# A LoRA feed-forward block with routed experts: weight chunks in two transfers each, and an earlier transpose of half 1

**Profiler page.** How to read it: one execution, slowest core, us unless ns; L and a number is a source line. 1 busy time by engine, 2 the same in 40 slices (tenths; PEclk the granted TensorE clock), 3 DMA queues, 4 the chain that set the end, 5 groups by cost and what they waited for, 6 DMA issues and landing times.

```text
span 78.7 us, 1055 instructions
## 1 busy us (share of the span) xinstructions
PE 70.4 (89%) x374; PEld 59.4 (76%) x374; DVE 43.3 (55%) x119; ACT 33.6 (43%) x73; POOL 11.6 (15%) x15
## 2 busy tenths in 40 slices
PE   6999679999999999999999999996899999999300
PEld 2279579999999999888888778873688888888000
DVE  0252599279999068999030260637916332719860
ACT  6441885779983022240003359267072016091400
POOL 4000000000000000000006057060060015060530
PEclk9999999999999999999999999999999999999985
DMA  0989999999970000000000000030330300110603
GB/s 16 290 222 390 381 432 437 403 289 347 393 272 16 0 0 0 4 8 0 0 0 0 0 0 0 0 133 0 137 133 0 133 8 0 59 74 35 231 0 133
DMA packets 4085, 9.80 MB, mean 124 GB/s; under 512 B 368, under 2 KB 1136, under 8 KB 3824
## 3 DMA queue, kind: packets, MB, share of 16 engines
q1 hardware_dynamic: 4080, 9.73, 33.8%
HBM read 7.63 MB, written 2.10 MB: 124 GB/s over the span
## 4 chain that ended last, share of the span: by engine, by line
PE 59%; DVE 9%; issue 9%; DMA 7%; ACT 6%; POOLq 2%; SPq 2%; POOL 2%; DVEq 1%; ACTq 0%
PE ps L552 21%; PE ps L483 10%; PE ps L581 9%; PE ps L531 7%; PE ps L491 7%; DMA fold_f<-w_fold 7%; PE ps L534 3%; DVE z_b L412 3%; POOLq L75 2%; ACT fold_f L271 2%; DVE fold L337 2%; PE ps L595 2%; DVE x_out L423 2%; POOL x_out L232 2%; ACT fold_f L278 1%
## 5 line engine op out<-in xcount | busy, mean ns | idle before, releaser
L552 PE MATMUL ps<-M,x 128*128 128x512 f32 x96 | 23.3, 392 | 0.0
L552 PEld LDWEIGHTS ps<-M,x 128*128 128x128 f32 x96 | 17.9, 188 | 3.7
L232 POOL TENSOR_TENSOR x_out<-x_out,z_b 128x512 f32<-128x512 f32 x8 | 10.8, 1353 | 63.3 <-DVE z_b L412 63.3
L483 PE MATMUL ps<-fold 128*128 128x384 f32 x60 | 11.5, 341 | 1.2 <-DVE fold L337 1.2
L271 ACT ACTIVATE fold_f<-z_b 128x512 f32<-128x512 f32 x7 | 4.4, 632 | 18.4 <-DVE z_b L412 18.3
L483 PEld LDWEIGHTS ps<-fold 128*128 128x128 f32 x60 | 10.2, 189 | 2.4 <-DVE fold L337 1.7
L337 DVE TENSOR_TENSOR fold<-fold_f,fold 128x640 fp32r<-128x640 f32 (+2 forms) x10 | 6.6, 690 | 6.7 <-ACT fold L238 6.6
L412 DVE TENSOR_TENSOR z_b<-ps,bias_b 128x512 f32<-128x512 f32 x8 | 5.4, 685 | 5.6 <-PE ps L552 5.6
L238 ACT ACTIVATE fold<-fold_f 128x640 fp32r<-128x640 f32 (+2 forms) x10 | 6.0, 627 | 4.4 <-DMA fold_f<-w_fold 4.3
L491 PE MATMUL ps<-fold 128*128 128x256 f32 x60 | 7.8, 282 | 0.0
L491 PEld LDWEIGHTS ps<-fold 128*128 128x128 f32 x60 | 7.6, 190 | 0.0
(11 more groups left out here) (55 smaller groups left out, 66.2 us busy)
## 6 DMA issues: line engine op xcount, KB each, us to landing
x_f<-x SPq DMA_DIRECT2D x2, 1024.0 KB, 10.5
x_out<-x_tok SPq DMA_DIRECT2D x2, 1024.0 KB, 16.1
fold_f<-w_fold SPq DMA_DIRECT2D x3, 640.0 KB, 6.4
out<-x_out SPq DMA_DIRECT2D x7, 256.0 KB, 2.0
fold_f<-w_fold SPq DMA_DIRECT2D x2, 192.0 KB, 2.5
route_f<-route_in SPq DMA_DIRECT2D x1, 288.0 KB, 7.7
fold_f<-w_fold SPq DMA_DIRECT2D x2, 128.0 KB, 2.9
B_f<-ffn_B SPq DMA_DIRECT2D x1, 256.0 KB, 11.4
```

The source lines that it names most:

```text
L232: pool.tensor_tensor(x_out[:, t, :], x_out[:, t, :], z_b[:, t % 3, :], ALU.add).then_inc(xz_done, 1)
L483: mm = pe.matmul(ps[:, a_bank(b), 0:384], fold[:, k, i, out_cols(b)], fold[:, k, j, C_IN_A], start=first, stop=last, skip_group_check=True)
L552: return pe.matmul(ps[:, Z_BANKS[t % 3], :], lhs, M[:, k, j, 0:O], start=(k == 0 and (i, j) == PRODUCTS[0]), stop=(k == KC and (i, j) == P ...
```

**Old kernel.**

| what | value |
|---|---|
| median of three runs | 82.54 us |
| the profiled execution's own time | 80.51 us |
| its span, first to last instruction | 78.7 us |
| TensorE (PE) busy | 70.4 us, 89% of the span |
| VectorE (DVE) busy | 43.3 us, 55% |
| ScalarE (ACT) busy | 33.6 us, 43% |
| TensorE in the chain that ended last | 59% |
| granted TensorE clock, mean | 0.983 of full speed |

**Reference program.**

```
# x: 32 x 32 x 512 = 1024 tokens of 512 features; 8 experts of rank 16
base   = x @ W.T
logits = x @ Wr.T + 5.0 * one_hot(language of the sequence)
gates  = softmax over the top 2 logits, 0 for the other experts
y = base + 2.0 * sum over e of gates[e] * (x @ A[e].T) @ B[e].T
z = y @ V.T + b
m = sum over e of p[e] * (y @ C[e]) @ G[e]
out = x + z + minimum(0.5 * |z| / (|m| + 1e-6), 1) * m
```

**Patch.** Chunks 1 to 3 of the weights come as two transfers of 640 columns each, with a semaphore for each. The first holds the columns of out blocks 0 and 1 and the first 384 input columns, the second the rest. TensorE waits for the high part of the first, then its low part, then the low part of the second; for blocks 0 and 1 both high-high products come first. The transposes of half 1 stand directly behind u of half 0 in TensorE's order, and gated_high(1) and gated_low(1) directly behind u_high(0) and u_low(0).

```diff
             for k in range(1, KC):
-                sp.dma_start(fold_f[:, k, :], w_fold[k]).then_inc(fold_in[k], 16)
+                sp.dma_start(fold_f[:, k, C_FIRST], w_fold[k][:, C_FIRST]).then_inc(first_in[k], 16)
+                sp.dma_start(fold_f[:, k, C_SECOND], w_fold[k][:, C_SECOND]).then_inc(second_in[k], 16)
...
             for k in range(1, KC):
-                for cols in (C_FIRST, C_SECOND):
-                    split_hi(fold[:, k, HI, cols], fold_f[:, k, cols], fold_in[k])
+                split_hi(fold[:, k, HI, C_FIRST], fold_f[:, k, C_FIRST], first_in[k])
+                split_hi(fold[:, k, HI, C_SECOND], fold_f[:, k, C_SECOND], second_in[k])
...
             u_high(0)
+            gated_high(1)
             square_z(1)
             square_z(2)
             square_m(0)
             square_z(3)
             square_m(1)
-            gated_high(1)
             square_m(2)
...
             u_low(0)
+            gated_low(1)
             add_bias(1)
             add_bias(2)
             finish(0)
             add_bias(3)
             finish(1)
-            gated_low(1)
             finish(2)
...
             def fold_chunk(k):
+                pe.wait_ge(hi_done, split_no(f"out {k}"))
+                for b in (0, 1):
+                    fold_A(k, b, HI, HI)
+                pe.wait_ge(lo_done, split_no(f"out {k}"))
+                for b in (0, 1):
+                    for i, j in PRODUCTS[1:]:
+                        fold_A(k, b, i, j)
                 pe.wait_ge(lo_done, split_no(f"in {k}"))
-                for b in range(FC):
+                for b in (2, 3, 4):
                     for i, j in PRODUCTS:
                         fold_A(k, b, i, j)
...
             u_half(0)
+            transpose_gated(1)
             z_of_gated(1)
             z_of_gated(2)
             m_tile(0)
             z_of_x(3)
             z_of_gated(3)
             m_tile(1)
-            transpose_gated(1)
             m_tile(2)
```

More of the change, by code:

```diff
@@ L136, in lora_ffn_kernel @@
         inB_in = sem("inB_in")
-        fold_in = [sem(f"fold_in{k}") for k in range(KC)]
+        first_in = [sem(f"first_in{k}") for k in range(KC)]
+        second_in = [sem(f"second_in{k}") for k in range(KC)]
         route_landed = sem("route_landed")
```

**Effect.** Change in run time: -3.0%.

The changed kernel took 78.52 us (median of four executions, 78.41 to 79.12). The kernel before, run beside it, took 81.88 us. The ratio is 0.9699 with a 95% interval of 0.961 to 0.9787: 3.0% faster, about 2.4 us.

What follows compares the result with a forecast made beforehand. From 10.3 us to the last store TensorE was taken to set the pace. Two waits removed, 1.2 + 1.0 = 2.2 us, passed on to the end, gave 82.54 - 2.2 = 80.3 us, range 78.8 to 82.0.

Steps and rivals of the forecast that it cites:

- The first wait: At chunk 1 TensorE waits 1.2 us for the low part of the weights; all 1.2 us were to go.
- The room that I saw for the second half of a chunk: At chunk 1, blocks 0 and 1's six products, some 1.1 us from 9.1, would cover the second half's low part near 9.4.
- The second wait: TensorE waits 1.0 us for the low part of half 1's gated rows; moved behind u, all 1.0 us would go.
- the term of 1.0 us: The gain forecast from having half 1's gated rows ready near 46.2 us, nine microseconds ahead of their use: 1.0 us.
- The way to slower: Before h, late x delays the splits and M_low by 2 us; with bias adds delaying m, 83.3 us; chance of over 2% slower 0.04.
- The bias adds: After the moved transposes and copies they would come some 0.7 us later, which tiles 3 and 4 don't wait for.

**Why the prediction was right in direction, and what it mis-sized.**

The main cause of the outcome: TensorE no longer stops in two places, and what it saves there reaches the end. From the first product of h to u of half 1 it needed 33.39 us in both traces of the kernel before, 33.46 with the weights' part alone (two transfers per chunk and waits by product, the transposes of half 1's gated rows left where they were), and 31.70 to 31.78 in all five traces of kernels with the transposes moved: 1.6 to 1.7 us. From there to m of the last tile the starts are 15.64 us apart before and after. With the weights' part alone the kernel was 1.3% faster (interval 0.9 to 1.8%), about 1.1 us; with the transposes and their copies moved and nothing else 1.8% (1.2 to 2.4%), about 1.4 us; with both 3.0% (2.1 to 3.9%), 0.9699 of the time before.

**The first wait: the forecast was that all of the 1.2 us at chunk 1 would go.** From end to end that came out (1.1 us by the timed runs, 0.7 to 1.5), and the wait is gone from the list of waits in every trace with two transfers. But the agreement is partly luck, as two errors offset each other. The wait cost more than its row: from the start of chunk 0's narrow products (256 columns) to that of chunk 1's it was 13.00 - 7.13 = 5.87 us before and 12.55 - 8.15 = 4.40 after, 1.47 apart. The line of before that this rests on:

```profile
13.00 1.95 PE L491 MATMUL ps<-fold 128*128 128x256 f32 x15
```

And not all of it was passed on: in the trace of the weights' part alone TensorE lost 0.2 us inside chunk 1 and, by the starts, 0.55 ahead of h. The pair of traces first at hand hides the gain: h starts at 23.57 before and 23.12 after, 0.45 us apart. Two things that differ between executions met there. In the first trace of before the weights came early (chunk 1 at 10.29, in a second trace at 10.90). In the first trace of after, chunk 0 ran at half rate for longer; a second trace of the same kernel had h at 22.33. Over two traces of each, h starts at 23.9 before and 22.7 after, 1.2 us apart.

**The room that I saw for the second half of a chunk was not always there.** I put the low part of the first half at 8.3 us and that of the second at 9.4. In the first trace of after they came at 8.7 (7.89 + 0.83) and about 10.2 (9.42 plus one subtraction of 0.82), in the second at 8.5 and about 9.3. With the weights' part alone TensorE started chunk 1 at 9.07, and the second half's low part came at about 10.2 (9.35 + 0.82), just too late for the six products of blocks 0 and 1 to cover it: the fifteen wide products (384 columns) took 2.83 us (11.90 - 9.07), 2.61 in the later chunks. With one transfer per chunk and the same waits by product, 0.6 us of waiting stayed.

**The second wait: the step that failed was its price.** I read 1.0 us from the row of TensorE's waits. The starts of the products say 1.35: fifteen products took 4.75 us with the wait and 3.40 without. The row counts from the modelled end of the last product to the start of the next, 1.03 us. In the stream a product lasts 0.39 us but the next starts 0.227 after it (3.40 / 15), so 0.16 us of that end is normally overlapped. And the three products behind the gap take 0.81 us (56.27 - 55.46) in place of 0.68: the first of them lasts 0.50 us, and its weight load starts only together with it:

```profile
55.46 0.53 PEld L552 LDWEIGHTS ps<-M,gt 128*128 128x128 f32 x3 [1.46 <-DVE gt L397]
```

Together 1.03 + 0.16 + 0.13 = 1.32 of the 1.35. The Trainium skill's page "TensorE: Matmul & The Clock Gate", section "Part 2: What happens when you issue a matmul", says the same of single products: one alone cannot hide its drain, a stream can. The trace agrees (0.39, by the modelled end, against 0.227).

What kept the high part back before was its place in ScalarE's queue. The transposes were through at about 51.0, and it was taken at 53.30:

```profile
50.38 0.60 PE L546 MATMUL ps<-ident,gated 128*128 128x128 f32 x4
```

Whether moving the two copies forward without the transposes would have done as much was not tried.

**And the move saved one more restart, which the forecast put at nothing.** Before, m of tile 0 waited for u's low part; after, the transposes fill that time. Before:

```profile
43.91 1.52 PE L552 MATMUL ps<-M,gt 128*128 128x512 f32 x6
...
45.48 0.53 PEld L595 LDWEIGHTS ps<-pB,u 128*128 128x128 f32 x3 [0.48 <-DVE u L402]
45.48 0.96 PE L595 MATMUL ps<-pB,u 128*128 128x512 f32 x3
...
46.29 2.89 PE L552 MATMUL ps<-M,x 128*128 128x512 f32 x12
```

And after:

```profile
43.89 1.64 PE L561 MATMUL ps<-M,gt 128*128 128x512 f32 x6
...
45.36 0.86 PE L604 MATMUL ps<-pB,u 128*128 128x512 f32 x3
...
46.06 2.89 PE L561 MATMUL ps<-M,x 128*128 128x512 f32 x12
```

From the first gated products after u of half 0 to u of half 1 before took 56.96 - 43.91 = 13.05 us, after, transposes included, 54.90 - 43.53 = 11.37. Of these 1.68 us, 1.35 are the wait. The rest is this restart: six gated products and three of m at 0.227 us each would take 2.04 us; they took 2.38 before (46.29 - 43.91), 0.34 more, and 2.17 after (46.06 - 43.89). What is left over after, 0.1 us, stands behind the transposes; before, it stood behind them too, at m of tile 2 (0.79 us in place of 0.68). So the term of 1.0 us was 1.7, by the traces.

**The sum.** Forecast 2.2 us, measured 2.4 by the ratio; 82.54 x 0.9699 = 80.06, against 80.3 forecast. The median itself, 78.52, lies below the range of 78.8 to 82.0, as the 82.54 that I took off from was high: beside the changed kernel before took 81.88 us, with 80.95 as its fastest.

**The way to slower, x late so that VectorE holds up h, was real only in part.** With the weights' part alone TensorE waited 0.4 us for M's first low part. But no later x is to be seen with two transfers: ScalarE's split of x began at 14.37 to 15.14 us in four traces with two transfers per chunk, and at 14.23 to 15.15 in four with one. And with the low part of pB taken after M's, that wait was gone and the time (77.89) was the whole change's beside it (78.04). The bias adds, forecast 0.7 us later, came 0.6 us later by TensorE's own time (5.44 us after the first product of u of half 0, 4.84 before), and TensorE waited for none of them.

What stays open: how much of the first part two transfers bring over waits by product alone. The timed runs (77.6 to 79.34) don't tell them apart.

**What to carry to other kernels.**

Price a stall of TensorE by the starts of its products, with it and without it, not by the row of its waits: 1.0 us in the row was 1.35 us of time, and 1.2 was 1.47. When operands are long ready and only queue order keeps their transposes and copies back, put the transposes where another engine's result is being waited for, and move the copies in the other engines' queues along with them; here both went together, and neither was tried alone. Size a change at the start of a kernel on timed runs or several traces; there two executions of one kernel differed by 0.6 to 0.8 us.

**What the runs showed of the hardware.**

TensorE's clock at the start differs between executions. The warm-up products of 512 columns start 0.43 us apart in both kernels, which at one column a cycle is 1.2 GHz. Then the views by stretch (busy us and count of each engine, granted clock, DMA share, GB/s) tell two traces of the kernel after apart. In the first:

```profile
5.50:6.00 0.50, 0.50 (x3) 0.50 (x2) 0.00 (x0) 0.21 (x1) 0.00 (x0) 1.00 0.78 287
6.00:6.50 0.50, 0.50 (x3) 0.50 (x3) 0.27 (x1) 0.20 (x1) 0.00 (x0) 1.00 1.06 364
```

In the second:

```profile
5.50:6.00 0.50, 0.50 (x5) 0.50 (x4) 0.00 (x0) 0.00 (x0) 0.00 (x0) 1.00 1.04 343
6.00:6.50 0.50, 0.50 (x5) 0.50 (x4) 0.00 (x0) 0.37 (x1) 0.00 (x0) 1.00 0.97 353
```

Three products in half a microsecond against five: 384 columns in 0.32 us, as in the first trace until about 6.7 us, are 1.2 GHz by the same working, and 0.174 us, the rate of the later chunks, is near 2.4. In the trace of the kernel with only the transposes and their copies moved, below, the same two spacings go with granted clocks of 0.50 and 1.00. TensorE was busy from 0.8 us on in both traces here. The column of the granted clock shows 1.00 in all four rows, so the spacing tells what the column doesn't. The late rise put chunk 1 at 9.94 in place of 8.96. By estimate the kernel before would not have paid for most of it, since its chunk 1 wasn't there until 10.3. The Trainium skill's page "TensorE: Matmul & The Clock Gate", section "Part 1: The HAM clock gate", says that the engine begins throttled, that activity releases it, and that the point of release varies between runs of one kernel; the traces agree, with the fast rate from about 4.5 and 6.7 us on here, and from 5.3 in the second trace of before.

The clock also fell again once. In the trace of the kernel with only that move TensorE stood idle for 2.0 us ahead of chunk 1, and afterwards ran at half clock:

```profile
9.00:11.00 2.00, 0.16 (x2) 0.00 (x0) 1.42 (x2) 1.84 (x4) 0.00 (x0) 1.00 1.03 407
11.00:13.00 2.00, 1.81 (x7) 1.81 (x8) 1.97 (x4) 1.78 (x4) 0.00 (x0) 0.65 1.03 432
13.00:15.00 2.00, 2.00 (x8) 2.00 (x7) 2.00 (x4) 0.83 (x2) 0.00 (x0) 0.50 1.01 426
15.00:17.00 2.00, 2.00 (x17) 2.00 (x16) 0.22 (x2) 1.85 (x1) 0.00 (x0) 1.00 1.02 337
```

The wide products from 13 to 15 us start 0.32 us apart, those of the next chunk 0.174. That execution took 81.29 us, the kernel's median is 79.45. None of the other traces, the longest stop in them 1.3 us, shows such a fall before the end; that the wait brought it about was not tried.
